# A fused mixture-of-experts megakernel: shared-expert products dealt into the expert loop, and the second expert product on split operands

## Chip, cores, metric

One core of one Trainium2 chip. The metric is the device time of one execution in microseconds, the median of several runs. Before the change three runs gave 667.02, 672.7 and 673.71.

## What is computed

Two layers on `x` (8 batches, 256 tokens, 256 features after flattening) with 32 text tokens per batch, so 2304 tokens of 256 features. Token mixing, linear attention, a ternary feed-forward product and an agent attention come first. The change sits in the last stage, a mixture of experts, cut here to what matters:

```python
def _gated_mlp(x, w1, w2):
    h = x @ w1.T
    y, g = jnp.split(h, 2, axis=-1)
    return y * jax.nn.silu(g) @ w2.T
scores = jax.nn.softmax(xf @ gate_w.T, axis=-1)
top_vals, top_idx = jax.lax.top_k(scores, 2)
w_dense = zeros.at[arange(T)[:, None], top_idx].set(top_vals)
h = jnp.einsum('td,ehd->teh', xf, W1)      # 8 experts, H = 192
y, g = jnp.split(h, 2, axis=-1)
eo = jnp.einsum('teh,edh->ted', y * jax.nn.silu(g), W2)
z = jnp.einsum('te,ted->td', w_dense, eo)
z = z + _gated_mlp(xf, Ws1, Ws2)           # the shared expert, H = 384
```

## The kernel before

The 2304 tokens are 18 tiles of 128 rows, in six groups of three tiles (384 rows). `mixture` normalises the groups, scores them, and sorts the (token, expert) pairs into 43 blocks of 128 rows (`NB`), each block of one expert. Every engine has its program written out by hand in the order in which it issues; semaphores tie them together.

The shared expert is done in 18 units (`shared_hidden`, L2124): unit k is one of three 128-wide slices of the hidden layer for one group. A unit is two halves (value and gate) of six products each. All fast products are made of split operands: `split_products` multiplies hi by hi, hi by lo and lo by hi. TensorE writes both halves, ScalarE takes Silu of the gate half (L2275), VectorE multiplies (`gated`, L2357), and after three units `shared_output` (L2136) multiplies the group by `ws2` in plain fp32, three tiles of three products. VectorE adds the tiles to the result (`take`, L2364). The first four groups (`FIRST = 4`) are done ahead of the expert loop; the last two, six units and six tiles of sums, behind it.

The expert loop runs over j = 0 to 44. GpSimd gathers the rows of a block by an indirect DMA (`gather`, L2571) into one of four buffers, and scatters finished blocks (`scatter`, L2579), the scatter of block j-8 behind the gather of block j. TensorE issues, in this order in iteration j:

- `hidden(j)`: six products of 384 columns, L662 to L664;
- `turn_rows(j+2)`: two transposes of gathered rows, L2169;
- `second(j-2)`: the second expert product, two plain fp32 products of 256 columns, which run as four instructions, L2198;
- `expert(j+1)`: the number of block j+1's expert, loaded into a register of TensorE's sequencer (L2162);
- `turn(j-1)`: two transposes of the gated hidden rows, L2189.

ScalarE does Silu (L2312), rounds turned rows to the hi part (L2286), copies a finished block out (L2319) and copies the turned hidden rows (L2324). VectorE multiplies value and gate (L2511) and makes the lo part of the rows (L2442). Each of the four kinds of result has two PSUM banks, used in turn: 0 and 1 for rows, 2 and 3 hidden, 4 and 5 turned hidden, 6 and 7 second product.

Dependence between the two last TensorE steps: `second(j-2)` waits on `ht_done`, the ScalarE copy of what `turn(j-2)` wrote one iteration earlier. `expert` and `turn` stand behind it in TensorE's program.

Behind the loop SyncE waits for all scatters, then fetches for each of the 18 tiles its two expert rows per token (L2070, 256 KB a tile, five buffers), VectorE adds them with their weights (`combine`, two dependent operations a tile, L2451), and SyncE stores the tile (L2082, 128 KB; the two text tiles by four 32 KB stores each, L2085). VectorE runs the last units' `gated`, `combine` and `take` in one hand-written order, so tiles wait for shared units. The expert weights `w2` lie as [96, 2, 8, 256].

Of the kernel before, what the change touches and what calls it, by code (L numbers as in the profile page):

```python
# [667 lines left out]
def attention_and_ffn(nc, g, ins):  # L668
# [5 lines left out]
    with ExitStack() as ctx:  # L674
# [78 lines left out]
        bias_in = sem("b_bias_in")  # L753
# [148 lines left out]
        def _(sp):  # L902
            for j in range(NP):
                sp.dma_start(bg[:, j:j + 1], g["W_g_b"].rearrange("(j p a) -> j p a", p=P, a=1)[j]
                             ).then_inc(bias_in, 16)
# [270 lines left out]
        def _(act):  # L1176
            def tables():
                act.wait_ge(tables_done, 1)
                nc.scalar.copy(spread[:], ps[:, 7, 0:P]).then_inc(tables_done, 1)
                act.wait_ge(bias_in, 16 * NP)  # L1180
# [11 lines left out]
            def gates(b, i):  # L1192
                act.wait_ge(gate_done, 2 * b + i + 1)
                if i == 0:
                    ge(act, y_done, NP * b)
# [122 lines left out]
        def _(dve):  # L1318
# [86 lines left out]
            def ffn_weights():  # L1405
                dve.wait_ge(w_in, 16 * (3 + FC))
# [239 lines left out]
def agent_attention(nc, g, ins):  # L1646

    with ExitStack() as ctx:
# [62 lines left out]
        def _(sp):  # L1711
            sp.dma_start(g["gate"][:], ins["gate_t"].rearrange("(c p) n -> p c n", p=P)).then_inc(later_in, 16)
            for e in range(E):
                sp.dma_start(g["w2"][:, :, e, :],
                             ins["W2_t"][e].rearrange("(c p) n -> p c n", p=HE // 2)).then_inc(later_in, 16)
            sp.dma_start(g["ws2"][:], ins["Ws2_t"].rearrange("(c p) n -> p c n", p=P)).then_inc(later_in, 16)
            sp.wait_ge(later_in, 16 * (2 + E))
# [162 lines left out]
def phase_cd(nc, g, ins, out):  # L1880
    with ExitStack() as ctx:
# [6 lines left out]
        g["w2"] = sb("w2", [HE // 2, 2, E, D])  # L1888
# [37 lines left out]
def mixture(nc, g, out):  # L1926

    with ExitStack() as ctx:
# [13 lines left out]
        NX, NY, NG = 4, 4, 5  # L1942
# [17 lines left out]
        x_hi = sb("d_x_hi", [P, NGR, FC, TP], F32R)  # L1960
        x_lo = sb("d_x_lo", [P, NGR, FC, TP], F32R)
# [47 lines left out]
        yo = [tiles[:, NX, :], tiles[:, NX + 1, :], sb("f_yo2", [P, D])[:], g["ub"][:]]  # L2009
# [4 lines left out]
        e_ht = place(6, HE // 2).rearrange("p (u k m) -> p u k m", u=2, k=2)  # L2014
        yg = x_hi[:, 0:FIRST].bitcast(F32).rearrange("p b c r -> p (b c r)")[:, 0:NG * 2 * D].rearrange("p (u k f) -> p u k f", u=NG, k=2)
# [15 lines left out]
        x_stored = [sem(f"d_x_stored{u}") for u in range(2)]  # L2031
# [17 lines left out]
        ht_done = sem("f_ht_done")  # L2049
        y_done = sem("f_y_done")  # L2050
        yo_done = sem("f_yo_done")

        fetched = [sem(f"z_fetched{u}") for u in range(NG)]
# [3 lines left out]
        def tile_of(b, t):  # L2057
            return hres[:, NT * b + t, :]

# [3 lines left out]
        def _(sp):  # L2063
            for b in range(NGR):
                sp.wait_ge(xn_done, b + 1)
                sp.dma_start(x_rows[b * TP:(b + 1) * TP].rearrange("(t p) f -> p t f", p=P), xn[:, b % 2]
                             ).then_inc(x_stored[b % 2], 16)
            def fetch(i):
                rows = y_rows[1:1 + 2 * NI * P].rearrange("(k i p) f -> p i k f", k=2, p=P)
                sp.dma_start(yg[:, i % NG], rows[:, i]).then_inc(fetched[i % NG], 16)  # L2070
# [3 lines left out]
            for i in range(NG):  # L2074
                fetch(i)
            for i in range(NI):
                sp.wait_ge(added, 2 * i + 2)
                if i + NG < NI:
                    fetch(i + NG)
# [9 lines left out]
        def _(pe):  # L2089
# [23 lines left out]

            def shared_hidden(k):
                b, i = k // NC, k % NC
                bank = 2 + 2 * (k % 2)
# [3 lines left out]
                for half in range(2):  # L2120
                    first = E * 2 * HE + half * HS + i * P
                    for fc in range(FC):
                        mm = split_products(nc, ps[:, bank + half, 0:TP], w1_hi[:, fc, first:first + P],
                                            w1_lo[:, fc, first:first + P], x_hi[:, b, fc, :], x_lo[:, b, fc, :],  # L2124
                                            fc == 0, fc == FC - 1)
                mm.then_inc(sh_done, 1)

            def shared_output(b):
                pe.wait_ge(s_ht_done, NC * (b + 1))
                for t in range(NT):  # L2130
# [4 lines left out]
                    for i in range(NC):  # L2135
                        mm = nc.tensor.matmul(ps[:, 6 + t // 2, (t % 2) * D:(t % 2) * D + D],  # L2136
                                              s_ht[:, b % 2, i, t * P:t * P + P], ws2[:, i, :],
                                              start=i == 0, stop=i == NC - 1)
                    if t:
                        mm.then_inc(z_done, 1)  # L2140

# [22 lines left out]
            def turn_rows(j):  # L2164
                u = j % 2
                pe.wait_ge(gathered[j % NX], 16 * (j // NX + 1))
                ge(pe, e_lo_done, j - 1)
                for fc in range(FC):
                    mm = nc.tensor.transpose(ps[:, u, fc * P:(fc + 1) * P], xg[j % NX][:, fc * P:(fc + 1) * P],  # L2169
                                             ident[:])  # L2170
# [13 lines left out]
            def turn(j):  # L2184
                u = j % 2
                pe.wait_ge(hg_done, j + 1)
                ge(pe, ht_done, j - 1)
                for k in range(2):
                    mm = nc.tensor.transpose(ps[0:HE // 2, 4 + u, k * P:(k + 1) * P],  # L2189
                                             hg[:, u, k * P:k * P + HE // 2], ident[:])  # L2190
                mm.then_inc(h_turned, 1)

            def second(j, e):
                u = j % 2
                pe.wait_ge(ht_done, j + 1)
                ge(pe, yo_done, j - 1)
                for k in range(2):
# [34 lines left out]
            for j in range(NB + 2):  # L2232
# [4 lines left out]
                if j == 2:  # L2237
                    pe.wait_ge(z_read, 2 * FIRST)
# [6 lines left out]

            pe.wait_ge(hg_done, NB)
            pe.wait_ge(ht_done, NB)
# [444 lines left out]
```

## Time and profile before

| What | us |
| --- | --- |
| median of three runs | 672.7 |
| the profiled execution | 667.48 |
| its span, first to last instruction | 665.7 |
| expert loop, first to last second product | 529.7 to 630.7 |
| first fetch to the end of the span | 634.3 to 665.7 |

Busy shares over the span: TensorE 85%, VectorE 65%, ScalarE 40%, GpSimd 32%; the TensorE clock granted was 0.928 of full speed on average and 1.00 in the loop.
### The profile page before, as it was taken

How to read it: one execution, taken by the hardware profiler on the slowest of the kernel's cores; microseconds unless marked ns; L12 is line 12 of the kernel's file. 1: busy time of each engine (PE TensorE's matmuls, PEld its weight loads, DVE VectorE, ACT ScalarE, POOL GpSimd, SP SyncE). 2: the span in 40 equal slices, each digit the busy share in tenths (PEclk: the TensorE clock that was granted, in tenths of full speed). 3: DMA queues.
4: the chain of work that ended last, by engine and by line, in shares of the span. 5: the costliest groups of instructions: out<-in, count | busy, mean ns of one | idle time of the engine just before them, and what ended most of it. 6: DMA issues, size and time to landing. Idle time of an engine off the chain costs nothing. (4 is left out here: it accounts for less than half of the span.)

```text
span 665.7 us, 10914 instructions
## 1 busy us (share of the span) xinstructions
PE 562.6 (85%) x3697; PEld 462.9 (70%) x3697; DVE 434.1 (65%) x1055; ACT 268.8 (40%) x561; POOL 214.8 (32%) x299
## 2 busy tenths in 40 slices
PE   5899768899999999889989867445998899999983
PEld 4799647586867777677868554224787799998782
DVE  2598967568778787787877766658579233222166
ACT  1533345253636354563717134302411255555410
POOL 2467750311011111111101023903102577777600
PEclk9999969699999999998999978576999899999997
DMA  7221203000000000000000061302200233333276
GB/s 228 70 64 63 64 2 95 1 1 1 1 1 1 1 1 1 1 1 1 1 1 1 7 232 31 89 1 71 72 1 0 72 103 104 105 104 104 88 232 202
DMA packets 27440, 36.97 MB, mean 56 GB/s; under 512 B 4541, under 2 KB 22782, under 8 KB 27390
## 3 DMA queue, kind: packets, MB, share of 16 engines
q1 hardware_dynamic: 23166, 24.78, 12.0%
q0 software_dynamic: 4224, 11.54, 5.5%
q8 instruction: 30, 0.49, 0.3%
q14 instruction: 20, 0.16, 0.1%
HBM read 25.95 MB, written 10.35 MB: 55 GB/s over the span
## 5 line engine op out<-in xcount | busy, mean ns | idle before, releaser
L1583 POOL TENSOR_TENSOR c_rstd<-c_ve,mhalf 128x2 f32<-128x2 f32 (+2 forms) x20 | 13.4, 672 | 156.4 <-DVE c_ve L561 156.4
L662 PE MATMUL ps<-b_x_hi,wa_hi 128*128 128x288 f32 x192 | 58.8, 306 | 6.0 <-DVE w1raw L1358 4.4
L2511 DVE TENSOR_TENSOR w1raw<-ps,w1raw 128x192 f32<-128x192 f32 x43 | 15.4, 358 | 68.1 <-ACT w1raw L2312 68.1
L663 PE MATMUL ps<-b_x_lo,wa_hi 128*128 128x288 f32 x192 | 57.2, 298 | 0.0
L664 PE MATMUL ps<-b_x_hi,wa_lo 128*128 128x288 f32 x192 | 57.1, 297 | 0.0
L2571 POOL DMA_INDIRECT kv<-x_rows,r_src_i x43 | 41.7, 970 | 28.5 <-DVE r_src_i L2433 11.1
L1219 ACT CAST b_y_hi<-b_yt 128x256 fp32r<-128x256 f32 x32 | 12.9, 402 | 89.3 <-DVE b_yt L1340 89.2
L1629 POOL TENSOR_TENSOR w1raw<-w1raw 128x288 f32<-128x288 f32 x16 | 16.1, 1026 | 96.4 <-DVE w1raw L1358 96.4
L2198 PE MATMUL ps<-w,w1raw 96*128 x172 | 44.5, 381 | 1.2 <-ACT w1raw L2324 1.2
L1018 PE MATMUL ps<-w1raw 64*128 64x160 f32 (+2 forms) x384 | 42.2, 341 | 1.2 <-DVE w1raw L1389 1.2
L1352 DVE TENSOR_TENSOR w1raw<-ps,decay 128x1024 f32<-128x1024 f32 x32 | 38.1, 1206 | 7.9 <-PE ps L1018 7.9
L662 PEld LDWEIGHTS ps<-b_x_hi,wa_hi 128*128 128x128 f32 x192 | 36.6, 191 | 9.1 <-DVE w1raw L1358 6.0
L1018 PEld LDWEIGHTS ps<-w1raw 64*128 64x128 f32 (+1 forms) x384 | 28.0, 167 | 17.1 <-issue 9.7
L1358 DVE SCALAR_TENSOR_TENSOR w1raw<-b_ex,w1raw 128x576 f32<-128x576 f32 x32 | 25.3, 790 | 19.8 <-ACT w1raw L1189 19.8
L663 PEld LDWEIGHTS ps<-b_x_lo,wa_hi 128*128 128x128 f32 x192 | 36.7, 191 | 0.3
L664 PEld LDWEIGHTS ps<-b_x_hi,wa_lo 128*128 128x128 f32 x192 | 36.7, 191 | 0.0
L279 PE MATMUL ps<-a_nk,a_ewt 128*128 128x256 f32 (+1 forms) x128 | 32.2, 399 | 2.5 <-ACT a_eq L357 2.5
L1035 PE MATMUL ps<-w1raw,b_v 128*64 128x288 f32 (+1 forms) x256 | 32.8, 379 | 1.5 <-DVE w1raw L1352 1.4
L662 PE MATMUL ps<-w_hi,f_w 128*128 x86 | 32.6, 380 | 0.8 <-DVE f_w L2442 0.8
L1185 ACT ACTIVATE b_ex<-ps 128x576 f32<-128x576 f32 x32 | 20.8, 651 | 28.6 <-PE ps L664 28.6
L2198 PEld LDWEIGHTS ps<-w,w1raw 96*128 96x128 f32 x172 | 29.3, 189 | 4.0 <-issue 1.7
L261 PE MATMUL ps<-a_wqkv,a_xt 65*128 65x192 f32 x128 | 24.8, 352 | 6.0 <-DMA a_wqkv<-in_wqkv 6.0
(383 smaller groups left out, 1606.9 us busy)
## 6 DMA issues: line engine op xcount, KB each, us to landing
d_x_hi<-y_rows SPq DMA_DIRECT2D x18, 256.0 KB, 3.7
w1raw<-in_W_t SPq DMA_DIRECT2D x8, 384.0 KB, 6.1
x_rows<-w1raw SPq DMA_DIRECT2D x6, 384.0 KB, 2.5
a_xt<-in_x_t SPq DMA_DIRECT2D x8, 256.0 KB, 3.5
a_xfl<-in_x_flat SPq DMA_DIRECT2D x8, 256.0 KB, 2.7
out<-hres SPq DMA_DIRECT2D x16, 128.0 KB, 3.4
w<-in_W_t SPq DMA_DIRECT2D x8, 192.0 KB, 3.9
w1raw<-in_Ws_t SPq DMA_DIRECT2D x1, 768.0 KB, 8.8
```

The costliest lines, as they stand in the source:

```text
L261: mm = nc.tensor.matmul(qkv[:, lt, h, 0:3 * F], x[:, h, lt * P:(lt + 1) * P], wqkv[:, :], start=True, stop=True)
L279: mm = nc.tensor.matmul(ps[:, 4 + part, t * D:(t + 1) * D], ewt[:, s, t * P:(t + 1) * P], nk[:, b % 2, s, part * D:(part + 1) * D], start= ...
L662: nc.tensor.matmul(out, x_hi, w_hi, start=start, stop=False)
L663: nc.tensor.matmul(out, x_hi, w_lo, start=False, stop=False)
L664: return nc.tensor.matmul(out, x_lo, w_hi, start=False, stop=stop)
L1018: mm = nc.tensor.matmul(ps[keys, bank(j) + r, col:col + n], qk[rows, NP + j, s * P:s * P + m], qk[rows, j, T - n:T], start=True, stop=True)
L1035: mm = nc.tensor.matmul(ps[DK * r:DK * r + DK, 6 + j % 2, T - n:T], v[:, s, h * DK:(h + 1) * DK] if s < 2 else v_text[keys, h * DK:(h + 1) ...
L1185: nc.scalar.activation(ex[:, i % 2], ps[:, group(i):group(i) + 2, 0:T], ACT.Exp)
L1352: nc.vector.tensor_tensor(a[:, j % 2], ps[:, bank(j):bank(j) + 2, 0:AW], g["decay"][:, 2 * j:2 * j + 2, :], ALU.mult).then_inc(masked, 1)
L1358: nc.vector.scalar_tensor_tensor(out=qk[:, qk_tiles(i), 0:T], in0=ex[:, i % 2], scalar=1.0, in1=qk[:, qk_tiles(i), 0:T], op0=ALU.min, op1= ...
L2198: mm = nc.tensor.matmul(ps[:, 6 + u, 0:D], e_ht[:, u, k, :], w2[:, k, bass.ds(e, 1), :].rearrange("p a f -> p (a f)"), start=k == 0, stop= ...
L2571: pool.indirect_dma_start(xg[j % NX], None, x_rows, bass.IndirectOffsetOnAxis(ap=src_i[:, j:j + 1], axis=0)).then_inc(gathered[j % NX], 16)
```

## The change

- The last two groups' units and sums are issued inside the loop. `chunks` lists 18 pieces: twelve halves of units (six products each) and six tiles of sums. One piece is dealt behind `turn` in iterations j = 4, 6, ..., 38. Their Silu and `gated` follow in ScalarE's and VectorE's loops.
- To free banks, rows use bank 0 alone, the second product bank 1, the turned hidden rows bank 4, a dealt unit bank 5 and bank 6, sums bank 7.
- `second` runs on split operands: five products on rounded data (hi and lo of `w2` and of the turned hidden rows; the second chunk of 64 hidden rows carries hi and lo stacked) in place of two plain fp32 ones. VectorE makes the lo parts in the loop (`split_h`, two operations a block), and `second` now waits on them (`lo_ht_done`). The gated rows are written in two operations. ScalarE (`round_w2`) and VectorE (`split_w2`) split `w2` ahead of the loop; `w2` is loaded as [128, 2, 8, 256] by two DMAs with zero rows added.
- Six gather buffers and six result buffers in place of four.
- Behind the loop only fetch, add and store are left: three buffers of two tiles, two DMAs of 256 KB each, and the four operations of two tiles interleaved (`combine_two`).
- A wait for a bias is moved to the later place where the bias is used (`gates`).

```diff
-        NX, NY, NG = 4, 4, 5
+        NX, NY, NG = 6, 6, 3
...
+        def chunks():
+            for b in range(FIRST, NGR):
+                first = NC * b
+                units = range(first + (b > FIRST), min(first + NC + 1, UNITS))
+                for k in units:
+                    yield from ((k, 0), (k, 1))
+                for t in range(NT):
+                    yield b, t, None
+
+        dealt = {4 + 2 * n: c for n, c in enumerate(chunks())}
...
             def turn_rows(j):
-                u = j % 2
                 pe.wait_ge(gathered[j % NX], 16 * (j // NX + 1))
-                ge(pe, e_lo_done, j - 1)
+                ge(pe, e_lo_done, j)
...
             def turn(j):
                 u = j % 2
                 pe.wait_ge(hg_done, j + 1)
-                ge(pe, ht_done, j - 1)
...
+                ge(pe, lo_ht_done, j)
+                nc.tensor.transpose(ps[:, 4, 0:P], hg[:, u, 0:P], ident[:])
+                nc.tensor.transpose(ps[:, 4, P:2 * P], hg[:, u, P:2 * P], ident[:]
+                                    ).then_inc(h_turned, 1)
 
             def second(j, e):
                 u = j % 2
-                pe.wait_ge(ht_done, j + 1)
-                ge(pe, yo_done, j - 1)
-                for k in range(2):
-                    mm = nc.tensor.matmul(ps[:, 6 + u, 0:D], e_ht[:, u, k, :],
-                                          w2[:, k, bass.ds(e, 1), :].rearrange("p a f -> p (a f)"),
-                                          start=k == 0, stop=k == 1)
+                pe.wait_ge(lo_ht_done, j + 1)
+                ge(pe, yo_done, j)
...
+                out = ps[:, 1, 0:D]
+                nc.tensor.matmul(out, e_ht[:, u, 0, :], weights(w2_hi, 0), start=True, stop=False)
+                nc.tensor.matmul(out, e_ht[:, u, 0, :], weights(w2_lo, 0), start=False, stop=False)
+                nc.tensor.matmul(out, e_ht_lo[:, u, :], weights(w2_hi, 0), start=False, stop=False)
+                for w in (w2_hi, w2_lo):
+                    mm = nc.tensor.matmul(out, e_ht[:, u, 1, :], weights(w, 1), start=False, stop=w is w2_lo)
                 mm.then_inc(y_done, 1)
...
                 if 1 <= j <= NB:
                     turn(j - 1)
-
-            pe.wait_ge(hg_done, NB)
-            pe.wait_ge(ht_done, NB)
-            shared_hidden(NC * FIRST)
-            pe.wait_ge(yo_done, NB)
-            for b in range(FIRST, NGR):
-                shared_hidden(NC * b + 1)
-                shared_hidden(NC * b + 2)
-                if b + 1 < NGR:
-                    shared_hidden(NC * b + 3)
-                shared_output(b)
+                c = dealt.get(j, ())
+                if len(c) == 2:
+                    later_unit(*c)
+                if len(c) == 3:
+                    later_sums(c[0], c[1])
...
+            def split_h(j):
+                u = j % 2
+                dve.wait_ge(ht_done, j + 1)
+                V.tensor_tensor(e_ht_lo[:, u, :], ps[:, 4, 0:P], e_ht[:, u, 0, :].bitcast(F32), ALU.subtract)
+                rows = slice(HE - P, P)
+                V.tensor_tensor(e_ht[rows, u, 1, :], ps[rows, 4, P:2 * P],
+                                e_ht[rows, u, 1, :].bitcast(F32), ALU.subtract).then_inc(lo_ht_done, 1)
...
+            for j in range(NB + 2):
                 u = j % 2
...
+                    V.tensor_tensor(hg[:, u, 0:HE], ps[:, 2 + u, 0:HE], e_si[:, u, :], ALU.mult)
+                    V.tensor_tensor(hg[:, u, HE:2 * P], ps[:, 2 + u, P:HE], e_si[:, u, P:HE], ALU.mult
+                                    ).then_inc(hg_done, 1)
                 if j + 2 < NB:
                     split_rows(j + 2)
+                if 1 <= j <= NB:
+                    split_h(j - 1)
+                if unit_after(j) is not None:
+                    gated(unit_after(j))
```

## Rows read from the trace of the kernel before

**Rows 1.** Busy time of each engine by stretch: inside the loop, and behind it.

```profile
540.00:560.00 20.00, 20.00 (x121) 18.33 (x120) 5.68 (x17) 10.52 (x34) 15.12 (x17) 1.00 0.33 102
...
640.00:666.00 26.00, 14.13 (x70) 12.27 (x69) 17.64 (x41) 1.47 (x3) 0.00 (x0) 0.85 0.70 218
```

**Rows 2.** The chain of waits, late in the loop: start, us, what.

```profile
585.44 0.99 POOL y_rows L2579
...
588.01 0.99 POOL y_rows L2579
```

**Rows 3.** Timeline of one block in the loop, TensorE and ScalarE's copy.

```profile
582.38 0.38 PE L2189 MATMUL ps<-ident,w1raw 128*96 128x128 f32 x2
...
582.52 0.42 PE L662 MATMUL ps<-w_hi,f_w 128*128 x1
...
582.78 0.33 PE L663 MATMUL ps<-w_lo,f_w 128*128 x1
...
582.85 0.37 ACT L2324 COPY w1raw<-ps 96x256 f32<-96x256 f32 x1
...
582.95 0.34 PE L664 MATMUL ps<-w_hi,f_w 128*128 x1
...
583.65 0.38 PE L2169 MATMUL ps<-ident,kv 128*128 128x128 f32 x2
...
583.87 1.03 PE L2198 MATMUL ps<-w,w1raw 96*128 x4
...
584.73 0.39 PE L2189 MATMUL ps<-ident,w1raw 128*96 128x128 f32 x2
```

**Rows 4.** Timeline, products of 256 columns on split operands, in the attention.

```profile
151.80 0.28 PE L664 MATMUL ps<-b_wo_hi,b_y_lo 128*128 128x256 f32 x1
151.92 0.28 PE L662 MATMUL ps<-b_wo_hi,b_y_hi 128*128 128x256 f32 x1
```

**Rows 5.** Timeline behind the loop: the sums of one group.

```profile
641.66 4.15 PE L2136 MATMUL ps<-ws,x 128*128 128x256 f32 x18
```

**Rows 6.** Groups by line, 480 us to the end: busy us, mean ns.

```profile
L2442 DVE TENSOR_TENSOR f_w<-ps,f_w 128x256 fp32r<-128x256 f32 x43 | 17.8, 415 | 8.1 <-ACT f_w L2286 8.1
...
L2511 DVE TENSOR_TENSOR w1raw<-ps,w1raw 128x192 f32<-128x192 f32 x43 | 15.4, 358 | 68.1 <-ACT w1raw L2312 68.1
...
L2409 DVE TENSOR_TENSOR w1raw<-w1raw,r_blk 128x1548 bf16<-128x1548 f32 x1 | 1.8, 1762 | 0.0
```

**Rows 7.** Single lines, second product's sequencer work in the block of rows 3.

```profile
L2198 PEldq FUSED_REGOPS  x2: 46/46/46, 583.3 to 583.4; - x2
```

**Rows 8.** Single lines, 600.5 to 602.4 us: the sequencer late, after a wait.

```profile
L2162 PEldq TENSOR_LOAD <-r_bex_i x1: 302/302/302, 601.2 to 601.2; - x1
...
L2198 PE MATMUL ps<-w,w1raw x4: 379/379/407, 601.2 to 601.8; 96*128 x4
L2198 PEldq FUSED_REGOPS  x2: 46/46/46, 601.0 to 601.1; - x2
...
L2189 PE MATMUL ps<-ident,w1raw x2: 270/272/274, 602.1 to 602.2; 128*96 128x128 f32 x2
```

**Rows 9.** Timeline, start of the loop.

```profile
524.55 0.65 ACT L2286 CAST f_w<-ps 128x256 fp32r<-128x256 f32 x2 [6.71 <-PE ps L2169]
...
524.95 0.75 DVE L2442 TENSOR_TENSOR f_w<-ps,f_w 128x256 fp32r<-128x256 f32 x2 [6.52 <-ACT f_w L2286]
...
529.72 1.03 PE L2198 MATMUL ps<-w,w1raw 96*128 x4
```

**Rows 10.** Timeline, end of the loop and the fetches behind it.

```profile
629.84 1.12 PE L2198 MATMUL ps<-w,w1raw 96*128 x4 [0.60 <-ACT w1raw L2324]
...
634.29 4.02 SPq L2070 DMA_DIRECT2D d_x_hi<-y_rows  x6
...
636.92 1.92 DVE L2451 SCALAR_TENSOR_TENSOR hres<-d_x_hi,r_wk,hres 128x256 f32<-128x256 f32 x4 [2.76 <-DMA d_x_hi<-y_rows]
```

**Rows 11.** Timeline of SyncE's queue, the last stores.

```profile
660.62 3.59 SPq L2085 DMA_DIRECT2D out<-hres  x8
```

More of the change, by code:

```diff
@@ L2030, in mixture @@
         z_read = sem("d_z_read")
-        x_stored = [sem(f"d_x_stored{u}") for u in range(2)]
+        moved = [sem(f"d_moved{u}") for u in range(NG)]
         const = sem("r_const")
@@ L2112, in turn_scores, with hidden_half @@
                 mm.then_inc(gate_done, 1)
+            def hidden_half(k, half):
+                b, i = k // NC, k % NC
+                first = E * 2 * HE + half * HS + i * P
+                for fc in range(FC):
+                    mm = split_products(nc, ps[:, shared_bank(k) + half, 0:TP], w1_hi[:, fc, first:first + P],
+                                        w1_lo[:, fc, first:first + P], x_hi[:, b, fc, :], x_lo[:, b, fc, :],
+                                        fc == 0, fc == FC - 1)
+                return mm
             def shared_hidden(k):
-                b, i = k // NC, k % NC
-                bank = 2 + 2 * (k % 2)
                 if k == 0:
@@ L2119, in shared_hidden, with sums @@
                 ge(pe, s_ht_done, k - 1)
[L2120 to L2126, printed above, removed]
+                hidden_half(k, 0)
+                hidden_half(k, 1).then_inc(sh_done, 1)
+            def sums(b, t, bank):
+                for i in range(NC):
+                    mm = nc.tensor.matmul(ps[:, bank, (t % 2) * D:(t % 2) * D + D],
+                                          s_ht[:, b % 2, i, t * P:t * P + P], ws2[:, i, :],
+                                          start=i == 0, stop=i == NC - 1)
+                return mm
             def shared_output(b):
@@ L2134, in shared_output, with later_unit, later_sums @@
                         pe.wait_ge(score_done, 2 * NGR - (t == 0))
[L2135 to L2138, printed above, removed]
+                    mm = sums(b, t, sums_bank(b, t))
                     if t:
                         mm.then_inc(z_done, 1)
+            def later_unit(k, half):
+                if half == 0:
+                    pe.wait_ge(s_ht_done, k)
+                    pe.wait_ge(z_read, 2 * FIRST)
+                mm = hidden_half(k, half)
+                if half:
+                    mm.then_inc(sh_done, 1)
+            def later_sums(b, t):
+                if t == 0:
+                    pe.wait_ge(s_ht_done, NC * (b + 1))
+                    pe.wait_ge(z_read, 2 * b)
+                if t == 2:
+                    pe.wait_ge(z_read, 2 * b + 1)
+                mm = sums(b, t, sums_bank(b, t))
+                if t:
+                    mm.then_inc(z_done, 1)
             def count():
@@ L2274, in shared_silu, with round_w2 @@
                 ge(act, s_ht_done, k - 1)
-                nc.scalar.activation(s_si[:, k % 2, :], ps[:, 3 + 2 * (k % 2), 0:TP], ACT.Silu).then_inc(s_silu_done, 1)
+                nc.scalar.activation(s_si[:, k % 2, :], ps[:, shared_bank(k) + 1, 0:TP], ACT.Silu).then_inc(s_silu_done, 1)
+            def round_w2(c, half):
+                es = slice(half * E // 2, (half + 1) * E // 2)
+                n = P if c == 0 else HE - P
+                for first in range(0, P, n):
+                    last = nc.scalar.copy(w2_hi[first:first + n, c, es], w2[0:n, c, es])
+                last.then_inc(hi_done, 1)
             def row_part():
@@ L2502, in _ @@
             gated(11)
+            split_w2(0)
+            split_w2(1)
             split_rows(0)
```

159 lines of the change are left out of this document (88 added, 71 removed).

## The prediction

> **What bounds the kernel now.** Read the stages first. Inside the loop TensorE is busy all of the 20 us and its clock is at full speed, while GpSimd is at 15 of 20; behind the loop no engine is full, but the DMA engines are at 0.70 with 218 GB/s [rows 1]. Then the chain of waits: late in the loop it runs through GpSimd, scatter to scatter in 2.57 us [rows 2]. The timeline of one block gives TensorE's price from start to start: `turn` 0.14, `hidden` 1.13, `turn_rows` 0.22, `second` 0.86, together 2.35 [rows 3]. So TensorE (2.35) and GpSimd (2.57 once gathers and scatters alternate) are nearly level. From the first second product at 529.72 to the last at 629.84 there are 42 gaps in 100.1 us, 2.38 each [rows 9, 10]. Third stage: the first fetch is issued at 634.29 and the span ends at 665.7, 31.4 us later [rows 10].
>
> **The change, step by step.**
>
> *Work that TensorE gains and loses.* A split product of 256 columns takes 0.12 (151.80 to 151.92) [rows 4], so five take 0.60 in place of 0.86: 0.26 less in each of 43 blocks, 11.2 in all. A dealt half is six products of 384 columns at 0.17 (582.78 to 582.95) [rows 3], 1.02; a tile of sums is a third of 4.15, 1.38 [rows 5]. Twelve halves and six tiles are 20.5 us. A block without a piece is then 2.09 us of TensorE work. By work alone 42 gaps are 42 x 2.09 + 20.5 = 108.3, 8 us more than now. GpSimd's 42 x 2.57 = 108 lies beside it and adds nothing.
>
> The change puts `split_h` into it: two VectorE operations of 128 columns. No row shows that size; 256 columns take 0.415 and 192 take 0.358 [rows 6], a line through them gives 0.30, and the second starts before the first has ended. Bounds for the pair are 0.36 (one of the 192-column operations) and 0.72 (two); I take 0.55, nearer the upper end, and 0.08 for the additional hand-over. Three more products to address and issue: the addresses of two products lie 0.1 apart [rows 7], so between 0 and 0.3; I take 0.1, since part of it runs beside the first products. The chain becomes 0.84 + 0.08 + 0.55 + 0.08 + 1.1 + 0.1 = 2.75 us, against 2.09 of work. The shorter `second` no longer covers the register load either.
>
> Behind an iteration with a piece nothing stalls: 2.09 + 1.02 = 3.11 and 2.09 + 1.38 = 3.47 are above 2.75. Of the 40 gaps up to the last register load 18 carry a piece and 22 don't: 12 x 3.11 + 6 x 3.47 + 22 x 2.75 = 118.6. The last two gaps load no number: 0.84 + 0.08 + 0.55 + 0.08 + 0.60 = 2.15 each, 4.3. The sum is 122.9, 22.8 more than 100.1. The last product is 0.26 shorter. At the start bank 0 alone puts the conversions of the first rows one behind the other: between 0 and 2 us, taken as 1. Loop: +23.5.
>
> *Single banks.* A new wait on a bank counts if its reader is later than what TensorE waits for anyway. Bank 1 is read by one copy behind `second`, bank 0 by a copy and a 0.415 subtraction that run beside `second` and the next `hidden`, bank 4 by the same `split_h` for which `second` waits. I take 0; what it could cost is the third rival. The Trainium skill, Perfetto Trace Analysis, section Matmuls, says that independent groups should rotate through banks so that evacuation overlaps the next group. By that rule the change pays for every group; by the rows only the data wait binds, and two banks for the turned rows would not shorten it.
>
> *Edits at nothing.* Splitting `w2`: two VectorE operations of 2048 columns, 1.76 x 2048/1548 = 2.3 each [rows 6], 4.7 in an idle time of 6.5, and ScalarE's last rounding in 6.7 [rows 9]; without that cover up to 4.7. The second gated operation (at most 0.36) lies in the 1.6 us that VectorE waits before each gated product (68.1/43) [rows 6]. Dealt Silu and `gated` run while the piece's block is still being worked on. Six gather and result buffers let GpSimd run ahead, which gains nothing once TensorE sets the pace (at most two steps, 2.6, if it did not). The wider load of `w2` is 0.5 MB more, 1.7 us at the rate below, in an earlier stage; 0 to 1.7. The moved bias wait: 0, either way under 0.5.
>
> *Behind the loop.* Removed are 20.5 us of TensorE work and its hand-overs, but what is late next is the DMA: 18 fetches of 256 KB are 4.72 MB, with 11 tiles stored ahead of the last fetch 6.16 MB. 218 GB/s at a share of 0.70 [rows 1] make 311 when full, so 19.8 us. The first landing took 636.92 - 634.29 = 2.6 [rows 10], of which 0.8 are its bytes: 1.8 to add. Then three of the last four additions (1.92 for four) [rows 10], 1.4, the eight text stores 3.6, and 1.5 from the last issue to the end of the span [rows 11]. Sum 28.1, against 31.4: -3.3. Bounds: 25.0 if only the additions limit (2.6 + 36 x 0.48 + 3.6 + 1.5), 31.4 if nothing is gained.
>
> *Sum.* +23.5 - 3.3 = +20.2 on the profiled execution's 667.5: 687.7. That execution is the fastest of the runs shown; the median is 5.2 higher. Whether this excess returns is open, so I forecast the middle between 687.7 and 692.9: 690.
>
> **Rivals.**
>
> *The sequencer is not held (not slower).* Place: the wait of `second`, on the 22 gaps without a piece. If register load and `turn` get ahead of it, these gaps are 2.09 and the kernel ends 22 x 0.66 = 14.5 earlier, 673.2 in the profiled execution's terms, +0.9%: no change. For it: TensorE shows no gap there today. Against it: the addresses come 0.08 after the copy [rows 3, 7]. It decides below a gap of 2.14 us, where the loss is under 1%.
>
> *The same, and the additions alone set the tail.* 673.2 - 3.1 = 670.1, +0.4%. For it: TensorE's waits leave VectorE's order and the additions are interleaved. Against it: 7.1 MB have to move.
>
> *Every single bank stands in TensorE's line.* This is the skill's rule taken at its word. Copy and subtraction of the rows (0.37 + 0.415) would be added to each of 40 gaps: +31, about 719. Against it: they have all of `second`, `turn` and the next `hidden`, 1.9 us, to finish.
>
> **How the numbers follow.** Forecast 0.67; first rival 0.16; both together 0.07; banks 0.03; something that no row shows, such as a cheaper loop, 0.07. About 1% (6.7 us) is what a measurement of this kernel can tell from no change. The forecast and the banks are slower, but for 0.03 at the forecast's lower edge; of the first rival two thirds (0.11) stay within 1%, of the second 0.06, with 0.01 below; what no row shows counts as faster. That gives faster 0.08, same 0.20, slower 0.72. The forecast's own range is 679 to 699: 22 x 0.2 for the chain, 3 for the tail, 0 to 5 for the state of the runs. The range for all goes down to the rivals: 669 to 699.
>
> **What would show it.** Right: second products 2.7 us apart without a piece and 3.1 or 3.5 with one, the last near 653 us, the first fetch near 657; the sequencer's addresses about 1.5 us after `turn`; TensorE idle before `turn`, GpSimd waiting for ScalarE's result copies; first fetch to end near 28 with the DMA share near 0.8. Wrong: gaps of 2.1 in every other block; `turn_rows` waiting for VectorE; a tail under 25.

## The result, and the profile after

The changed kernel takes 693.8 us (median of 10 runs, 689.6 to 695.5) where the kernel before, on the same chip, takes 672.0: ratio 1.032, 95% interval 1.0285 to 1.036. It is slower. The profiled execution took 691.45 us, with a span of 689.7, against 667.48 and 665.7 before. One run further down was slow, the profiled one of `turn` ahead (691.36 us), so its time is left out, and of its trace only the loop is read, where the granted clock was 1.00 as in the others.

The same stages as in [rows 1]: columns are the stretch, its length, then TensorE, weight load, VectorE, ScalarE and GpSimd busy (instructions), clock, DMA share and GB/s.

```profile
540.00:560.00 20.00, 19.04 (x124) 17.63 (x123) 11.38 (x39) 9.34 (x28) 13.16 (x14) 1.00 0.29 88
640.00:660.00 20.00, 14.47 (x82) 11.93 (x81) 7.38 (x26) 6.93 (x21) 7.05 (x8) 0.90 0.13 47
660.00:690.00 30.00, 0.00 (x0) 0.00 (x0) 15.04 (x36) 0.00 (x0) 0.00 (x0) 0.50 0.74 241
```

TensorE still looks busy in the loop, but has gaps (19.04 us busy of 20 in this stretch). VectorE has twice its work, and GpSimd less in 20 us, because blocks come more slowly. Behind the loop TensorE has nothing left; the DMA share is 0.74.

The timeline of two blocks, from one `turn` to the third (lines answer to [rows 3]):

```profile
560.02 0.27 PE L2252 MATMUL ps<-ident,w1raw 128*128 128x128 f32 x1
...
560.49 0.38 ACT L2396 CAST e_ht<-ps 128x256 fp32r<-128x256 f32 x1
...
560.90 0.29 DVE L2527 TENSOR_TENSOR d_xs<-ps,e_ht 128x128 fp32r<-128x128 f32 x1 [0.31 <-ACT e_ht L2396]
...
561.21 0.29 DVE L2529 TENSOR_TENSOR e_ht<-ps,e_ht 64x128 fp32r<-64x128 f32 x1
...
561.64 0.38 PE L2265 MATMUL ps<-d_xs,e_ht 128*128 x1
...
562.22 0.28 PE L2269 MATMUL ps<-w,e_ht 128*128 x1
...
562.80 0.30 PE L2252 MATMUL ps<-ident,w1raw 128*128 128x128 f32 x1 [0.31 <-issue]
...
565.29 0.36 PE L2265 MATMUL ps<-d_xs,e_ht 128*128 x1
...
565.97 0.27 PE L2252 MATMUL ps<-ident,w1raw 128*128 128x128 f32 x1
```

The chain can be read off: `turn` at 560.02, copy done at 560.87, `split_h` done at 561.50, `second` from 561.64, and the next `turn` only at 562.80, though the last product has left the line by 562.34. That gap is 2.78 us; the next, with a dealt half in it, 3.17. What fills the time ahead of `turn` is in the sequencer's own work, single lines of 559.5 to 563 us (answering to [rows 7, 8]; the column after the count is min/median/max in ns, then first and last start):

```profile
L2227 PEldq TENSOR_LOAD <-r_bex_i x1: 301/301/301, 562.0 to 562.0; - x1
L2227 PEldq SEQ_ASSERT  x2: 18/18/18, 559.6 to 562.6; - x2
...
L2265 PEldq FUSED_REGOPS  x1: 46/46/46, 561.5 to 561.5; - x1
```

The addresses of `second` are computed at 561.5, when `split_h` ends and no earlier; the register load follows at 562.0 and is over at 562.6; then comes `turn`. The table of waits (engine, tile and line waiting, releaser: us in total, times, longest) tells the same stall otherwise:

```profile
POOL y_rows L2668 <- ACT w1raw L2391: 39.1, 27, 4.0
DVE d_xs L2527 <- ACT e_ht L2396: 28.8, 41, 1.7
PEld ps L2252 <- DVE w1raw L2603: 10.3, 21, 0.6
```

Its last row puts `turn`'s waiting down to the gated product on VectorE. That is a semaphore which `turn` names. Single lines of the same stretch show when that product ran:

```profile
L2603 DVE TENSOR_TENSOR w1raw<-ps,w1raw x2: 215/216/216, 560.0 to 562.1; 128x64 f32<-128x64 f32 x2
```

The `turn` at 562.80 needs the first of the two (the second belongs to the next block), and that one ended at 560.3, 2.5 us before. So the register load is what stands between; the first experiment tests this.

Start and end of the loop, and the part behind it (timeline, answering to [rows 9 to 11]):

```profile
526.68 0.41 PE L2233 MATMUL ps<-ident,kv 128*128 128x128 f32 x2 [1.01 <-DVE f_w L2514]
...
532.25 0.38 PE L2265 MATMUL ps<-d_xs,e_ht 128*128 x1
...
656.55 0.57 PE L2265 MATMUL ps<-d_xs,e_ht 128*128 x1 [1.24 <-DVE e_ht L2529]
...
661.09 2.92 SPq L2111 DMA_DIRECT2D d_xs<-y_rows  x6
...
664.56 1.68 DVE L2539 SCALAR_TENSOR_TENSOR hres<-d_xs,r_wk,hres 128x256 f32<-128x256 f32 x4 [8.14 <-DMA d_xs<-y_rows]
...
683.23 1.67 DVE L2539 SCALAR_TENSOR_TENSOR hres<-d_xs,r_wk,hres 128x256 f32<-128x256 f32 x4 [1.16 <-DMA d_xs<-y_rows]
...
684.54 3.58 SPq L2126 DMA_DIRECT2D out<-hres  x8
```

First to last second product is 124.3 us in place of 100.1; first fetch to the end of the span 28.6 in place of 31.4.

### The profile page after: what moved, and what is told of

The parts are those of the page before. It is cut to its first block and busy times, and to the rows that moved or that the text cites. A ratio compares the mean times of both kernels' runs of the same rounds, so it can differ in the third digit from the quotient of the medians.

```text
span 689.7 us, 11205 instructions
## 1 busy us (share of the span) xinstructions
PE 560.1 (81%) x3740; PEld 461.3 (67%) x3740; DVE 469.4 (68%) x1186; ACT 277.1 (40%) x567; POOL 217.2 (31%) x299
## 3 DMA queue, kind: packets, MB, share of 16 engines
q1 hardware_dynamic: 23582, 25.30, 11.4%
## 5 line engine op out<-in xcount | busy, mean ns | idle before, releaser
L2668 POOL DMA_INDIRECT y_rows<-w1raw,r_dst_i x43 | 42.4, 986 | 44.0 <-ACT w1raw L2391 39.1
L2660 POOL DMA_INDIRECT kv<-x_rows,r_src_i x43 | 43.9, 1020 | 23.9 <-issue 12.5
L1017 PEld LDWEIGHTS ps<-w1raw 64*128 64x128 f32 (+1 forms) x384 | 28.1, 167 | 17.1 <-issue 10.1
L1183 ACT ACTIVATE b_ex<-ps 128x576 f32<-128x576 f32 x32 | 20.9, 652 | 28.6 <-PE ps L664 28.6
L2527 DVE TENSOR_TENSOR d_xs<-ps,e_ht 128x128 fp32r<-128x128 f32 x43 | 12.5, 291 | 28.8 <-ACT e_ht L2396 28.8
L2384 ACT ACTIVATE w1raw<-ps 128x192 f32<-128x192 f32 x43 | 14.3, 332 | 42.6 <-PE ps L664 42.6
```

Source lines behind the costliest of these rows:

```text
L1017: mm = nc.tensor.matmul(ps[keys, bank(j) + r, col:col + n], qk[rows, NP + j, s * P:s * P + m], qk[rows, j, T - n:T], start=True, stop=True)
L1183: nc.scalar.activation(ex[:, i % 2], ps[:, group(i):group(i) + 2, 0:T], ACT.Exp)
L2660: pool.indirect_dma_start(xg[j % NX], None, x_rows, bass.IndirectOffsetOnAxis(ap=src_i[:, j:j + 1], axis=0)).then_inc(gathered[j % NX], 16)
L2668: pool.indirect_dma_start(y_rows, bass.IndirectOffsetOnAxis(ap=dst_i[:, j:j + 1], axis=0), yo[j % NY], None).then_inc(y_stored[j % NY], 16)
```

## The experiments

The theory: TensorE's sequencer takes its program in order, stands at the wait of `second`, and starts the next block's register load only then; `split_h` makes that wait late. Each kernel below starts from the changed one. The last column is the kernel before, timed beside it. The ratios given with the runs are estimates of their own, with intervals, and not quotients of these medians.

| kernel | us, first to last second product | time, us | before, us |
|---|---|---|---|
| before | 100.1 | | 672.0 |
| changed | 124.3 | 693.8 | 672.0 |
| load moved ahead of `second` | 113.5 | 679.9 | 672.4 |
| `turn` moved ahead | 116.4 | 682.3 | 672.4 |
| pieces behind the loop | 115.8 | 693.7 | 672.4 |
| plain second product, 64-row chunk | 132.1 | 701.5 | 672.4 |
| plain second product, whole rows | 117.8 | 686.1 (one run) | 669.3 |
| `split_h` left out | 109.3 | 676.2 (one run) | 669.3 |
| `turn` and load ahead | 107.0 | 674.0 | 669.3 |
| the same, sums behind the loop | 100.9 | 667.9 | 669.3 |
| the same, two banks for rows | 99.1 | 663.7 | 669.9 |
| the same, text stores on two queues | 99.1 | 664.4 | 669.9 |
| changed, half the additions behind the loop | 124.3 | 696.1 (one run) | 669.9 |

**The register load ahead of `second`.**

```diff
                 if j + 2 < NB:
                     turn_rows(j + 2)
+                if j + 1 < NB:
+                    of.append(expert(j + 1))
                 if j == 2:
                     pe.wait_ge(lo_done, NGR + 2)
                 if j >= 2:
                     second(j - 2, of[j - 2])
-                if j + 1 < NB:
-                    of.append(expert(j + 1))
```

> The register load of the next expert's number moves ahead of second in TensorE's program; nothing else changes. Theory (TensorE's sequencer takes its program in order and stands at second's wait; the load and its address work, 0.6 us, then lie between second and turn in the 22 gaps without a piece): a gap without a piece becomes 0.85 (turn to the end of ScalarE's copy) + 0.03 + 0.63 (split_h pair) + 0.14 + 0.60 (the products) = 2.25 us, where the changed kernel shows 2.77; gaps with a half (3.17) or sums stay. 22 x 0.52 = 11.4 us less: about 680 on an execution of 691.5, ratio to the kernel before 1.015. Rival A (turn waits for the gated product on VectorE, which is what the table of waits names): the load is not in the line, gaps stay at 2.77, time 690 to 694, ratio 1.032. Rival B (the products and transposes themselves take the 2.77): the same, no change.

Measured: 679.9 us, ratio 1.0139 (1.007 to 1.0209). One gap without a piece, `turn` to `turn`, in its timeline:

```profile
561.61 0.27 PE L2252 MATMUL ps<-ident,w1raw 128*128 128x128 f32 x1
...
562.08 0.38 ACT L2396 CAST e_ht<-ps 128x256 fp32r<-128x256 f32 x1
...
562.80 0.29 DVE L2529 TENSOR_TENSOR e_ht<-ps,e_ht 64x128 fp32r<-64x128 f32 x1
...
563.23 0.38 PE L2265 MATMUL ps<-d_xs,e_ht 128*128 x1
...
563.92 0.27 PE L2252 MATMUL ps<-ident,w1raw 128*128 128x128 f32 x1
```

and the load in its sequencer, single lines of 561 to 563.5 us:

```profile
L2227 PEldq TENSOR_LOAD <-r_bex_i x1: 297/297/297, 562.3 to 562.3; - x1
...
L2265 PEldq FUSED_REGOPS  x1: 46/46/46, 563.1 to 563.1; - x1
```

The load now runs at 562.3, while `split_h` is still to come, and `turn` follows `second` by 0.69 in place of 1.16. The gap is 2.31 and the loop 10.8 us shorter, of 11.4 expected. Nothing was done to the gated product, and yet the table of waits has only 0.2 us left for `turn`, in one place: rivals A and B fall. One moved line gives back about half of what the change lost: 10.8 of the 24.2 us in the loop.

**`turn` ahead of `second`.**

```diff
                 if j < NB:
                     hidden(j, of[j])
+                if 1 <= j <= NB:
+                    turn(j - 1)
                 if j + 2 < NB:
                     turn_rows(j + 2)
...
-                if 1 <= j <= NB:
-                    turn(j - 1)
```

On ScalarE the copy of the turned block, and on VectorE `split_h`, move ahead of the rows' conversion of the same iteration.

> turn moves from behind second to just behind hidden, on ScalarE the copy of the turned block and on VectorE split_h move ahead of the next block's row conversions; the register load stays behind second. Theory (the loop is paced by the chain turn, copy, split_h, second, register load, turn): between turn and second now lie a whole hidden and turn_rows more, so second's operands are there when the sequencer reaches it and no gap without a piece is set by the chain. They fall from 2.77 to the work, 2.1, or to the scatter and gather of a block on GpSimd, 2.57, where that is later; first to last second product 108 to 112 us in place of 124.3, time about 677, ratio to the kernel before 1.005 to 1.015. Rival (TensorE's own work with the dealt pieces takes 124 us, or VectorE's three products a block do): gaps stay at 2.77, no change from 691.

Measured: 682.3 us (median of three runs), ratio 1.0167 (1.0095 to 1.0239); the loop took 116.4, above the expected 108 to 112. The timeline says why:

```profile
571.83 0.36 PE L2265 MATMUL ps<-d_xs,e_ht 128*128 x1
...
573.07 0.42 DVE L2514 TENSOR_TENSOR f_w<-ps,f_w 128x256 fp32r<-128x256 f32 x1
...
573.91 0.36 PE L2265 MATMUL ps<-d_xs,e_ht 128*128 x1
...
574.88 0.19 PEld L662 LDWEIGHTS ps<-d_xs,w_hi 128*128 128x128 f32 x1 [0.35 <-issue]
```

and the sequencer's single lines of 573 to 575 us:

```profile
L2265 PEldq FUSED_REGOPS  x1: 46/46/46, 573.8 to 573.8; - x1
...
L2227 PEldq TENSOR_LOAD <-r_bex_i x1: 298/298/298, 574.2 to 574.2; - x1
```

Without a piece the gap is 2.08, the bare work, as the theory has it. With a half it is 3.5 to 3.7 where the work is 3.11: the load stayed behind `second`, and the piece behind it starts 0.35 late. The chain was gone, the bare load was not. The sequencer came late to the load for another reason than `split_h`, which ended at 573.04. `turn_rows`, which stands ahead of `second`, waits for the subtraction of rows that frees bank 0 (L2514), and that ended at 573.49; the addresses of `second` follow at 573.8 and the load at 574.2. So it took the load's place and, most likely, the single bank of the rows together. The second part is read from the trace alone: no run has `turn` ahead with two row banks and the load in its old place.

**Pieces behind the loop.**

```diff
-        dealt = {4 + 2 * n: c for n, c in enumerate(chunks())}
+        dealt = {NB + 2 + n: c for n, c in enumerate(chunks())}
```

The loops of TensorE and ScalarE run on over the 18 pieces; VectorE does each group's `gated` and `take` between the additions, as in the kernel before.

> The pieces of the last two groups are all put behind the loop, with the additions dealt among them as in the kernel before; split second product, single banks and six buffers stay. Theory (a gap without a piece is set by the chain at 2.77, and a piece is hidden in part by it): every gap is 2.77 and the last two 2.35, so first to last second product is 40 x 2.77 + 2 x 2.35 = 115.5 us against 124.3; the pieces cost the loop 8.8 us though they are 20.5 us of work. Behind the loop 31.4 us as in the kernel before in place of 28.6: time 691.5 - 8.8 + 2.8 = 685.5, ratio about 1.025. Rival (the dealt pieces bring the waits into the loop, by bank or by order): without them the gaps fall to 2.1 to 2.4, the loop to 100 or less, time about 668, ratio 1.00.

Measured: 693.7 us, ratio 1.0337 (1.027 to 1.0404). The loop is as expected: 115.8 (115.5), gaps of 2.72 to 2.91 without any piece (the last two 2.3), so the pieces don't bring the stall; 20.5 us of them cost the loop 8.5. The end was not as expected: first fetch to the end 39.7 us against the 31.4 of the kernel before. The timeline behind the loop shows TensorE idle ahead of five of the six units and between the sums:

```profile
652.25 0.44 PE L662 MATMUL ps<-d_xs,w_hi 128*128 128x384 f32 x1 [1.17 <-DVE x L2429]
...
655.44 1.67 DVE L2539 SCALAR_TENSOR_TENSOR hres<-d_xs,r_wk,hres 128x256 f32<-128x256 f32 x4 [3.24 <-DMA d_xs<-y_rows]
...
657.63 0.44 PE L662 MATMUL ps<-d_xs,w_hi 128*128 128x384 f32 x1 [3.03 <-DVE x L2429]
...
666.95 1.56 PE L2173 MATMUL ps<-ws,x 128*128 128x256 f32 x6 [0.85 <-DVE hres L2436]
```

With one pair of banks for the units and one bank for sums, each group waits until VectorE has read the last. In the loop other work lies between; here none does. The longest stall, 3.03, has a second cause: on VectorE four additions that had waited 3.24 us for fetched rows stand ahead of the gated product. How much of the 8.3 us is the banks and how much that order was not tried separately. This is the place where the rule that the prediction weighed (the Trainium skill, Perfetto Trace Analysis, Matmuls: independent groups should rotate through banks) agrees with a row, at about 1.17 us for a unit with no additions ahead of it.

**The split of the second product undone.**

```diff
-        e_ht = sb("e_ht", [P, 2, 2, P], F32R)
+        e_ht = sb("e_ht", [P, 2, 2, P])
...
-                nc.tensor.matmul(out, e_ht[:, u, 0, :], weights(w2_hi, 0), start=True, stop=False)
...
+                for k, n in enumerate((P, HE - P)):
+                    mm = nc.tensor.matmul(out, e_ht[0:n, u, k, :],
+                                          w2[0:n, k, bass.ds(e, 1), :].rearrange("p a f -> p (a f)"),
+                                          start=k == 0, stop=k == 1)
```

`round_w2`, `split_w2` and `split_h` are taken out, and `second` waits for ScalarE's copy.

> Only the split of the second product is undone: two plain products from the unsplit w2, no split_h, no split of w2; dealing, single banks and six buffers stay. Theory: the chain loses the split_h pair (0.63 + 0.03), and the longer products (0.86) lie over the register load again, so a gap without a piece is set by TensorE's work, 2.35; with a half 3.4, with a tile of sums 3.75. 22 x 2.35 + 12 x 3.4 + 6 x 3.75 + 2 x 2.1 = 119.2 us against 124.3: time about 686, ratio 1.025. So split products that are 11 us less work for TensorE would be worth +5 us here. Rival (the register load's place alone matters, not split_h): gaps without a piece stay above 2.6, and with 18 x 0.26 more in the others the time is 694 or more, ratio 1.035 or more. Rival (single banks): gaps stay at 2.77 or above, the same time.

Measured: 701.5 us, ratio 1.0453 (1.0384 to 1.0522), a miss: gaps of 2.69 without a piece and 3.75 with a half, loop 132.1. The timeline of `second` and `turn`:

```profile
561.88 1.23 PE L2266 MATMUL ps<-w,e_ht 128*128 x4
...
562.40 0.29 PEld L2266 LDWEIGHTS ps<-w,e_ht 64*128 64x128 f32 x2 [0.33 <-issue]
...
563.03 0.14 PEld L2252 LDWEIGHTS ps<-ident,w1raw 128*128 128x128 f32 x1 [0.33 <-DVE w1raw L2598]
563.03 0.33 PE L2252 MATMUL ps<-ident,w1raw 128*128 128x128 f32 x1
```

The weight load stands idle 0.33 ahead of the 64-row weights and 0.33 ahead of the full-height transposes behind them, in a block with a piece too. The edit had brought something of its own. So it was done again, with the second chunk over all 128 rows (`e_ht[:, u, k, :]` by `w2[:, k, ...]`, whose added rows are zeros):

> As e5_plain_second, but the second chunk of both operands takes all 128 rows (the added rows of w2 are zeros), so no product has 64 rows. In e5_plain_second a gap without a piece measured 2.69 and TensorE stood 0.33 us ahead of the 64-row weights and 0.33 ahead of the next turn. Theory A (that stall belongs to the change of the product's height, 128 to 64 and back): both stalls go, gaps without a piece are 2.35, as in the kernel before, first to last second product 119, time about 686. Theory B (it belongs to the plain product's hand-overs or to the register load behind it): gaps stay at 2.6 to 2.7, loop 130 or more, time about 700.

Measured: 686.1 us in one run. Gaps are 2.35 to 2.37 without a piece and 3.4 with a half, loop 117.8: theory A. From `second` to `turn` 0.87 us pass where the 64-row chunk took 1.15:

```profile
560.88 1.03 PE L2266 MATMUL ps<-w,e_ht 128*128 x4
561.75 0.27 PE L2252 MATMUL ps<-ident,w1raw 128*128 128x128 f32 x1
```

The gap is 0.34 shorter (2.69 to 2.35), and 42 times that is the 14.3 us between the two loops: the two idle times of 0.33 overlapped in part with products, and cost 0.34 together. With the programs in this order the changed kernel's five quick products, 11 us less work, cost its loop 6.5 us against the plain ones (124.3 to 117.8).

**`split_h` left out.**

```diff
-                pe.wait_ge(lo_ht_done, j + 1)
+                pe.wait_ge(ht_done, j + 1)
...
-                nc.tensor.matmul(out, e_ht_lo[:, u, :], weights(w2_hi, 0), start=False, stop=False)
+                nc.tensor.matmul(out, e_ht[:, u, 0, :], weights(w2_hi, 0), start=False, stop=False)
```

> split_h is left out: second and turn wait for ScalarE's copy alone, and the third of the five products takes the rounded operand in place of its remainder (so the remainder of the turned block is missing from the result); order, load and pieces stay. Theory: the chain of a gap without a piece loses the two VectorE operations and one hand-over, 0.63 + 0.03: 2.77 becomes 2.11, about the work, 2.1. First to last second product 124.3 - 22 x 0.64 - 2 x 0.66 = 109 us, time about 677 on an execution of 691.5. Rival (the place of the register load alone costs the time, since moving it gave 10.8 us): the load is still bare behind second, gaps stay at 2.6 or more, loop 120 or more, time 688 or more.

The kernel leaves out the lo parts of both chunks, and its third product repeats the first. Measured: 676.2 us in one run, loop 109.3, second products 2.08 apart without a piece. The load is in its old place: without the late wait it is hidden again, as it was before the change. So removing the wait or moving the load each takes away the load's part of the stall; it takes both to make it.

**`turn` and load both ahead.** As with `turn` ahead, and `of.append(expert(j + 1))` right behind `hidden`.

> As e3_turn_early, and the register load moves from behind second to just behind hidden. In e3_turn_early the gap without a piece was 2.08 but the one with a half 3.4 to 3.6, since TensorE stood 0.35 between second and the piece while the load ran. Theory: the load now runs while TensorE works off hidden, all gaps are at the work, 2.09, 3.11 and 3.47, together 108.3, with GpSimd's 42 x 2.57 = 108 beside it: first to last second product 108 to 111, time 675 to 678, ratio to the kernel before 1.00 to 1.01. Rival (TensorE's sequencer is held by another wait, turn_rows standing for the subtraction that frees bank 0, and not by the load): gaps with a piece stay at 3.4 to 3.6, loop 115 to 116, time about 683, ratio 1.017.

Measured: 674.0 us, ratio 1.0086 (1.0054 to 1.0119). Gaps are 2.07 to 2.09 without a piece, 3.12 to 3.17 with a half, 3.36 to 3.40 with sums; loop 107.0. The stalls between blocks are gone (the first gaps aside), and the kernel is still slower than before: 20.5 us of pieces stand in the loop against 11 us saved on the products.

**Sums behind the loop.** The twelve halves are dealt to every third block; `shared_output` of the last two groups follows the loop on banks 6 and 7, and their additions go between those of the first fetched rows.

> As e6_turn_and_load_early, with the six tiles of sums taken out of the loop and put behind it on two banks (their additions between the first additions of fetched rows), and the twelve halves dealt to every third block in place of every second. Theory: TensorE's work in the loop falls by 8.3 us to 100; GpSimd, 2.57 a block, then paces it, as in the kernel before: first to last second product 100 to 106. The sums lie under the 4.5 us of the last scatter and the first landing of the fetches; behind the last second product 33 to 35 us pass to the end. Time 667 to 674, ratio 0.99 to 1.005. Rival (the tail pays for the sums what the loop saves): loop 102, tail 41, time 677 or more, ratio 1.01.

Measured: 667.9 us, ratio 0.9978 (0.9943 to 1.0013), loop 100.9, first fetch to the end 28.0. The sums are hidden under the last scatters and the first landing, as expected.

**Two banks for the turned rows.**

```diff
-                ge(pe, e_lo_done, j)
+                ge(pe, e_lo_done, j - 1)
...
-                    mm = nc.tensor.transpose(ps[:, 0, fc * P:(fc + 1) * P],
+                    mm = nc.tensor.transpose(ps[:, 5 * (j % 2), fc * P:(fc + 1) * P],
```

> As e7_sums_behind, with the turned rows in two banks by turns (0 and 5; the dealt halves move to 6 and 7). Theory (the single bank costs at the start of the loop alone, where the second rows' transposes stood 1.01 us for the subtraction of the first): the second transposes follow the first at once, the first second product comes 1 to 1.4 us earlier, the 42 gaps stay at 100 to 101; time 1.0 to 1.4 us below e7_sums_behind (667.9), ratio to the kernel before 0.994 to 0.997. Rival (every single bank stands in TensorE's line): the gaps shrink too, 42 of them to 96 or less, ratio 0.99 or less.

Measured: 663.7 us, ratio 0.9899 (0.9865 to 0.9933). This version is faster than both kernels, by 1% against the one before. The stretch answering to [rows 1]:

```profile
540.00:560.00 20.00, 19.88 (x139) 19.29 (x138) 12.94 (x46) 10.92 (x35) 15.27 (x16) 1.00 0.34 101
```

Where it came from was only half foreseen. From the first rows' transposes to the first second product 0.5 us went (6.49 to 6.02), not 1 to 1.4. But the gaps gave 1.75 as well (100.85 to 99.1): gaps of 2.1 to 2.7 without a piece became 2.07. So once the chain and the load are out of the way, the single row bank does stand in TensorE's line, though at 0.04 us a gap on average and not the 0.78 of the third rival. The rest of the 3.2 us between the two profiled spans is the stages ahead, 2.0 earlier here, less an end that took 1.0 more. The edit doesn't touch the stages ahead, and in the last version measured, the same code took 1.9 more up to there; that the end owes nothing to the edit isn't shown.

**The additions behind the loop.** In `combine_two` of the changed kernel only `k = 0` is kept.

> From the changed kernel: behind the loop the additions of the second expert's rows are left out (so that half of the routed sum is missing from the result); their rows are still fetched, and every store stays. Theory (the fetches and stores set the part behind the loop, VectorE stands for landings): first fetch to the end stays between 27.5 and 28.6 us, the last pair's two additions less (0.8) being all that can go; time 690 to 691.5. Rival (the chain of additions and the fetches that they release sets it): 18 additions of 0.42 go, 7.6 us, first fetch to the end about 21, time about 684.

One run: first fetch at 666.00, end 694.3, so 28.3 us against 28.6 with twice the additions (the 696.1 us of this run come from ahead of the loop: its first second product is at 537.2). VectorE waits for landings throughout:

```profile
669.51 0.88 DVE L2535 SCALAR_TENSOR_TENSOR hres<-d_xs,r_wk,hres 128x256 f32<-128x256 f32 x2 [8.19 <-DMA d_xs<-y_rows]
672.12 0.88 DVE L2535 SCALAR_TENSOR_TENSOR hres<-d_xs,r_wk,hres 128x256 f32<-128x256 f32 x2 [1.73 <-DMA d_xs<-y_rows]
...
688.08 0.88 DVE L2535 SCALAR_TENSOR_TENSOR hres<-d_xs,r_wk,hres 128x256 f32<-128x256 f32 x2 [1.20 <-DMA d_xs<-y_rows]
```

So the fetches and stores set the tail, and the additions don't.

**Text stores on two queues.** The last tile's four stores go from SyncE's program to the end of ScalarE's.

> As e9_two_row_banks, with the four text stores of the last tile issued on ScalarE's queue in place of SP's. In e7_sums_behind the eight stores took SP 3.58 us from the last additions on. Theory (the end waits for SP to issue them): four on each queue take 1.8, the end comes 1.8 us earlier; ratio to the kernel before 0.991 to 0.994. Rival (the end waits for the stores' bytes or landings): no change against e9_two_row_banks.

Measured: 664.4 us, ratio 0.9912 (0.9877 to 0.9947), no difference from the version without it. From the last additions' end to the end of the span 3.5 us passed in place of 4.7, but the last additions themselves came 0.4 later behind the first fetch. A gain of 0.9 in one pair of profiles and none in the times: inconclusive.

## Why the prediction was right

The forecast was 690 and the median is 693.8; on the profiled executions 687.7 was forecast and 691.45 measured. By its steps:

- *The chain.* 2.75 forecast, 2.78 measured in the gap shown. Its parts, with the forecast in brackets: `turn` to the copy's end 0.85 (0.84); the `split_h` pair with its hand-over 0.63 (0.63); the way to the next `turn` 1.30 (1.28, a hand-over, the 1.1 and the additional products). The load-early run and the run without `split_h` each cut it where the theory says, so the mechanism is shown. That the last part agrees so closely is in part luck. Its 1.1 us was read from [rows 8] as the way through the register load, but there the load is over before the products are:

```profile
L2162 PEldq SEQ_ASSERT  x1: 18/18/18, 601.8 to 601.8; - x1
```

  The last of the four products begins only at 601.8 [rows 8], and `turn` follows it by one slot at 602.1. The rows bounded the load's way by 1.1, they didn't measure it. In the changed kernel the load does set it, as it starts 0.5 us behind the first addresses (561.5 to 562.0) in place of 0.2 (601.0 to 601.2), more than the 0.1 taken for three more products.
- *The mix of gaps.* `turn` to `turn` they alternate as 2.77 and 3.17 (2.75, 3.11). The second products, which the prediction named as the sign, alternate 3.6 and 2.3 instead, since a second product is late in one iteration and the sequencer catches up under the piece in the next: the sum of a pair, 5.92, is that of 2.75 and 3.11 within 0.06, the single figures were not. The last two gaps are 2.38 and 2.32, not 2.15; the load-early run has 2.31 in each, so the chain without load was put 0.16 too short. Sum of 42: 124.3 against 122.9.
- *The start.* 2.5 us later, 1 forecast. 1.4 of it is between the first transposes and the first second product (5.59 to 6.97); the remaining 1.1 was there before the loop began, where executions of the same code differ by more (the first transposes at 523.36 and 525.30 in the last two versions).
- *Single banks at nothing.* Right for this kernel's gaps: with the load moved, they fell to 2.31 with every bank still single, and to 2.08 with `turn` ahead as well. Not a rule: with `turn` ahead alone the wait for bank 0 seems to have held the sequencer, units behind the loop waited about 1.17 us for their banks, and two row banks gave 1.75 us in the loop once nothing else bound.
- *Edits at nothing.* `split_w2` took 4.47 us (4.7 forecast) and lay in the idle time ahead of the first rows. GpSimd waited for results (39.1 us in all), which fits that six buffers gained nothing. Six against four buffers, the moved bias wait and the wider `w2` load weren't tried by themselves.
- *The tail.* 28.6 against 28.1, and set by fetches and stores, as the run with half the additions shows. The first landing took 3.5, not 2.6.
- *Rivals.* The first and second (the sequencer not held) fall with the load's place at 561.5 to 562.6 and with the load-early run. The third falls with the gaps.

So the 3.8 us by which the sum was short are 1.5 at the start, 1.4 in the gaps, 0.4 between the last product and the first fetch, and 0.5 in the tail. What the change lost is two things: a stall of 17.3 us in the loop (124.3 against 107.0 with `turn` and load ahead), and, without it, work moved from a place where the DMA hid most of it to one where nothing did (6.9 us more in the loop, 107.0 against 100.1, for 2.8 less in the tail).

## What to carry to other kernels

Before an engine's operands are made later, look at what stands behind the waiting instruction in the same program: a register load that was hidden becomes part of the chain, and moving that one line was worth 10.8 us. Count a piece of work by what hides it where it is now: under the last scatters and fetches the sums were free, in the full loop a tile of them cost 1.3 us (gaps of 3.38 in place of 2.08).
